# Block sums of the third weight on VectorE, attention slots beside key units, transposes one unit ahead

**Profiler page.** How to read it: one execution, slowest core, us unless ns; L and a number is a source line. 1 busy time by engine, 2 the same in 40 slices (tenths; PEclk the granted TensorE clock), 3 DMA queues, 4 the chain that set the end, 5 groups by cost and what they waited for, 6 DMA issues and landing times.

```text
span 2841.4 us, 39321 instructions; the slowest of 8 cores (2823.5 to 2841.4 us)
## 1 busy us (share of the span) xinstructions
PE 2645.7 (93%) x12838; PEld 1209.8 (43%) x12838; DVE 1597.5 (56%) x2163; ACT 1309.5 (46%) x2067; POOL 334.5 (12%) x212
## 2 busy tenths in 40 slices
PE   4999999998879998899999999989998999999998
PEld 2544444444334443444444443434343444444443
DVE  5400002554157768666666778887888744445564
ACT  3444442563155544566666576666666500001221
POOL 1000000000000001100000034343444300000000
PEclk9999999999989999999999999999999999999999
DMA  9778999796854432367655465656566472257664
GB/s 251 161 190 201 254 238 249 166 243 146 172 124 112 118 116 82 136 212 254 227 203 196 165 202 196 207 195 206 195 211 195 127 282 112 112 196 251 213 219 148
DMA packets 219199, 531.55 MB, mean 187 GB/s; under 512 B 50804, under 2 KB 143476, under 8 KB 184440
## 3 DMA queue, kind: packets, MB, share of 16 engines
q1 hardware_dynamic: 205464, 455.62, 49.1%
q0 software_dynamic: 13536, 73.41, 13.8%
HBM read 502.48 MB, written 85.20 MB: 207 GB/s over the span
## 4 chain that ended last, share of the span: by engine, by line
PE 69%; DVE 14%; issue 7%; DMA 5%; ACT 3%; DVEq 1%; ACTq 0%; POOL 0%; SPq 0%; POOLq 0%
PE pb L1477 25%; PE pb L1539 18%; PE pb L1372 13%; PE pb L1405 8%; PE pb L1430 4%; DVE raw L1003 2%; DVE raw L1142 2%; ACT ae L676 2%; DVE dt L1148 1%; DMA xs<-x 1%; DVE pb L928 1%; DVE hst L1216 1%; DVE sm L930 1%; DMA avg<-vscr 1%; DMA qkw<-wqk 1%
## 5 line engine op out<-in xcount | busy, mean ns | idle before, releaser
L1372 PE MATMUL pb<-XT,qkw 128*128 128x512 bf16 x2048 | 456.1, 382 | 7.4 <-DMA qkw<-wqk 7.4
L1477 PE MATMUL pb<-T2a,aform 128*128 128x512 bf16 x1408 | 340.9, 398 | 67.2 <-DVE dt L1148 66.2
L1539 PE MATMUL pb<-wf,hs 128*128 128x512 fp8e4 x1760 | 387.3, 380 | 2.7 <-DVE hs L1124 2.2
L1477 PE MATMUL pb<-T2b,aform 128*128 128x512 bf16 x1408 | 320.3, 380 | 5.9 <-DVE S1b L1033 5.9
L1372 PEld LDWEIGHTS pb<-XT,qkw 128*128 128x128 bf16 x2048 | 199.5, 99 | 242.3 <-issue 15.6
L910 DVE CAST K<-pb 128x512 bf16<-128x512 f32 x64 | 44.1, 690 | 424.0 <-PE pb L1372 424.0
L1539 PEld LDWEIGHTS pb<-wf,hs 128*128 128x128 bf16 x1760 | 172.5, 98 | 212.1 <-issue 6.0
L1477 PEld LDWEIGHTS pb<-T2a,aform 128*128 128x128 bf16 x1408 | 140.9, 101 | 256.4 <-issue 110.5
L668 ACT ACTIVATE gsl<-gsl 128x1024 f32<-128x1024 f32 x176 | 185.4, 1055 | 134.2 <-DMA gsl<-w 133.6
L1405 PE MATMUL pb<-wvb,XT 128*128 128x512 bf16 x1024 | 228.7, 385 | 14.2 <-ACT XT L660 14.2
L722 ACT ACTIVATE aform<-raw 128x1024 bf16<-128x1024 f32 x168 | 167.9, 1048 | 130.1 <-DVE raw L1003 126.9
(11 more groups left out here) (145 smaller groups left out, 3719.3 us busy)
## 6 DMA issues: line engine op xcount, KB each, us to landing
raw<-w SPq DMA_DIRECT2D x172, 1024.0 KB, 6.4
gsl<-w SPq DMA_DIRECT2D x176, 512.0 KB, 10.7
hb<-hscr SPq DMA_DIRECT2D x30, 1408.0 KB, 9.5
qkw<-wqk POOLq DMA_DIRECT2D x32, 1024.0 KB, 13.3
hscr<-hst SPq DMA_DIRECT2D x44, 512.0 KB, 3.5
wf<-w3f SPq DMA_DIRECT2D x14, 1408.0 KB, 9.1
y<-ob SPq DMA_DIRECT2D x32, 512.0 KB, 4.0
xs<-x POOLq DMA_DIRECT2D x14, 1024.0 KB, 18.3
```

Source lines behind the costliest of these rows:

```text
L1372: op = nc.tensor.matmul(pb[g % 3][:], qkw[jj % 3][:, k * 256 + h * 128:k * 256 + h * 128 + 128], XT[c][:, s * 8192 + k * 512:s * 8192 + k ...
L1477: op = nc.tensor.matmul(pb[b0 + bank][:], aform(s, form)[:, k * 128:k * 128 + 128], mov(k), start=(first and k == 0), stop=(k == 7), skip_ ...
L1539: op = nc.tensor.matmul(bank[:], sta(m), wf[form][:, 512 * m:512 * m + 512], start=(first and m == 0), stop=(m == NM - 1), skip_group_chec ...
```

**Starting point.**

| | us |
|---|---|
| time, median of 3 (2840.24 to 3117.74) | 2841.54 |
| profiled execution: its own time / its span on the slowest core | 2842.9 / 2841.4 |
| TensorE matmul busy | 2645.7 (93%) |
| VectorE busy | 1597.5 (56%) |
| ScalarE busy | 1309.5 (46%) |
| GpSimd busy | 334.5 (12%) |
| GpSimd's block sums, 22 of each of the five kinds, mean of the first kind | 2.115 each |
| TensorE idle in front of the products that wait for VectorE's `dt` | 66.2 |

**Reference program.**

```python
qkv = (x @ W_qkv).reshape(b, s, 3, 16, 128)
scores = jnp.einsum('bshd,bsHd->bshH', q, k) / sqrt(128)    # 16 x 16 per token
attn = jnp.einsum('bshH,bsHd->bshd', softmax(scores), v).reshape(b, s, 2048)
x = x + layernorm(attn @ W_out + b_out)

def quantize(w):
    gamma = mean(abs(w))
    return clip(round(w / (gamma + 1e-8)), -1, 1)

hidden = sigmoid(y @ quantize(w1).T) * (y @ quantize(w2).T)   # y = layernorm(x); 2048 -> 5632
x = x + layernorm(hidden @ quantize(w3).T)                    # 5632 -> 2048
```

**Patch.**

1. The five block sums per pair of row tiles of w3 go from GpSimd to VectorE, in the even FFN units 42 to 84: two behind the unit's second operation on PSUM, three behind the third.
2. The six attention slots that stood alone run beside the last six units of half 2. The first of them waits for 58 key evictions instead of 64. The first three partial units of the output projection (12 of 16 matmuls) then follow directly.
3. Transposes: two more PSUM banks, so that two row tiles are in flight; row tile 3 is transposed with row tile 2, and tiles 4 to 7 one unit earlier. The load of row tile 1 is issued second instead of after the constants.

```diff
+TN = {0: (0,), 1: (1,), 2: (2, 3), 3: (4,), 4: (5,), 5: (6,), 6: (7,)}
+TN.update({n: (n - 6,) for n in range(14, 22)})
...
         def sync_prog(e):
             e.dma_start(out=xs[0][:], in_=x_in[0:128, :]).then_inc(x0_ld[0], 16)
+            e.dma_start(out=xs[1][:], in_=x_in[128:256, :]).then_inc(x0_ld[1], 16)
...
-            e.dma_start(out=xs[1][:], in_=x_in[128:256, :]).then_inc(x0_ld[1], 16)
...
-                g_upto(128 + u + 3)
+                g_upto(128 + u + 3 if u < 63 else 191 + PRE)
+                if u - 64 in SC1 and SC1[u - 64] >= 2:
+                    vg_load(32 + SC1[u - 64])
...
-                        e.wait_ge(p_sum, 5 * m + i + 1)
+                        e.wait_ge(w3_sum_, 5 * m + i + 1)
...
-            for m in range(NM):                       # gpsimd_prog
-                e.wait_ge(raw_fr, FREED[("q", 2 * m + 1)])
...
-                nc.gpsimd.tensor_tensor(bsum[0][:], b12, b22, ALU.subtract, saturate=False).then_inc(p_sum, 1)
...
-                                         pbh[3 + q].rearrange("p (k t) -> p k t", k=8), AF.Copy).then_inc(t1_ev, 1)
+                                         pbh[3 + 2 * (i % 2) + q].rearrange("p (k t) -> p k t", k=8), AF.Copy).then_inc(t1_ev, 1)
...
             for u, (j, h, s) in enumerate(CU):        # scalar_prog; vector_prog and tensor_prog alike
                 attn_slot(SC0, u, 0)
+                if u >= 64 - PRE:
+                    attn_slot(SC1, u - 64, 32)
...
+            def block_sums(m, i0, i1):                # vector_prog
+                if i0 == 0:
+                    e.wait_ge(raw_fr, FREED[("q", 2 * m + 1)])
+                    if m >= 1:
+                        e.wait_ge(bs_st, 5 * 16 * m)
+                top, low = q8[2 * m % 3], q8[(2 * m + 1) % 3]
+                b11, b12, b21, b22 = top[:, 0:1024], top[:, 1024:2048], low[:, 0:1024], low[:, 1024:2048]
+                for i in range(i0, i1):
+                    p, r, op = ((b12, b22, ALU.subtract), (b11, b22, ALU.add), (b11, b12, ALU.add), (b21, b11, ALU.subtract),
+                                (b21, b22, ALU.add))[i]
+                    nc.vector.tensor_tensor(bsum[i][:], p, r, op, saturate=False).then_inc(w3_sum_, 1)
...
                 nc.vector.tensor_tensor(C22[:], Z[:], dt_[:], ALU.add).then_inc(f_d, 1)
+                if v >= 42 and v % 2 == 0 and v <= 84:
+                    block_sums((v - 42) // 2, 0, 2)
...
                 nc.vector.tensor_tensor(C22[:], W[:], C22[:], ALU.add).then_inc(f_d, 1)
+                if v >= 42 and v % 2 == 0 and v <= 84:
+                    block_sums((v - 42) // 2, 2, 5)
...
-                    if i >= 1:                        # t1_transpose
-                        e.wait_ge(t1_ev, 2 * (i - 1) + q + 1)
+                    if i >= 2:
+                        e.wait_ge(t1_ev, 2 * (i - 2) + q + 1)
...
-                    e.wait_ge(k_ev, 32 * (c + 1))     # scores
+                if b % 16 == 0:
+
+                    e.wait_ge(k_ev, 58 if n == 32 else 32 * (c + 1))
...
-            for k in range(-PRE, 64):                 # tensor_prog
+            for k in range(3):
+                wo_rows(k, 0, 12)
+            for k in range(64):
                 attn_slot(SC1, k, 32)
-                if k < 0:
-                    if 1 - PRE <= k <= 3 - PRE:
-                        wo_rows(k + PRE - 1, 0, 12)
-                    continue
```

More of the change, by code:

```diff
@@ L294, in build_program @@
         f_mul = S("f_mul")
+        w3_sum_ = S("w3_sum_")
         h_sum = S("h_sum")
@@ L324, in build_program @@
         o_ev = S("o_ev")
-        p_sum = S("p_sum")
         p_form = S("p_form")
@@ L414, in sync_prog @@
                     vg_load(33)
-                g_upto(128 + u + 3)
+                g_upto(128 + u + 3 if u < 63 else 191 + PRE)
+                if u - 64 in SC1 and SC1[u - 64] >= 2:
+                    vg_load(32 + SC1[u - 64])
             for k in range(-PRE, 64):
-                if k in SC1 and SC1[k] >= 2:
+                if k >= 0 and k in SC1:
                     vg_load(32 + SC1[k])
@@ L617, in gpsimd_prog @@
                 nc.gpsimd.tensor_tensor(blk(1, 0, h), blk(1, 0, h), blk(0, 0, h), ALU.subtract).then_inc(p_form, 1)
-            for m in range(NM):
-                e.wait_ge(raw_fr, FREED[("q", 2 * m + 1)])
[L621 to L624, removed]
-                nc.gpsimd.tensor_tensor(bsum[0][:], b12, b22, ALU.subtract, saturate=False).then_inc(p_sum, 1)
[L626 to L629, removed]
         def scalar_prog(e):
@@ L733, in scalar_prog @@
             for n in range(64):
-                if n < 8 or 14 <= n < 22:
-                    i = n if n < 8 else n - 6
+                for i in TN.get(n, ()):
                     t1_evict(i)
@@ L761, in scalar_prog @@
             for k in range(-PRE, 64):
-                attn_slot(SC1, k, 32)
                 if k < 0:
@@ L766, in scalar_prog @@
                     continue
+                attn_slot(SC1, k, 32)
                 if k >= 10 and k % 4 >= 2:
@@ L818, in scalar_prog @@
                         e.wait_ge(pl_st, 16 * (t - 2))
-                        e.wait_ge(p_sum, 5 * ((t - 3) // 2 + 1))
+                        e.wait_ge(w3_sum_, 5 * ((t - 3) // 2 + 1))
                     nc.scalar.activation(q8[t % 3][:], raw[r % 4][:], AF.Copy, bias=-MAGIC, saturate=False).then_inc(raw_fr, 1)
@@ L1065, in vector_prog @@
                     k_evict(1, u, j, h, s)
+                if u >= 64 - PRE:
+                    attn_slot(SC1, u - 64, 32)
+                    divided(32 + SC1[u - 64])
                 if u == 40:
                     gamma(0, 7)
-            for k in range(-PRE, 64):
+            for k in range(64):
                 attn_slot(SC1, k, 32)
-                if k < 0:
-                    divided(32 + SC1[k])
-                    continue
                 i = k // 4 - 1
@@ L1316, in t1_transpose @@
                 for q in range(2):
-                    if i >= 1:
-                        e.wait_ge(t1_ev, 2 * (i - 1) + q + 1)
+                    if i >= 2:
+                        e.wait_ge(t1_ev, 2 * (i - 2) + q + 1)
                     for k in range(8):
-                        op = nc.tensor.transpose(pbh[3 + q][:, 128 * k:128 * k + 128],
+                        op = nc.tensor.transpose(pbh[3 + 2 * (i % 2) + q][:, 128 * k:128 * k + 128],
                                                  t1[i % 2][:, 1024 * q + 128 * k:1024 * q + 128 * k + 128], ident[:])
@@ L1395, in tensor_prog @@
             for n, (b, i) in enumerate(AU):
[L1396 to L1399, removed]
+                for r in TN.get(n, ()):
+                    t1_transpose(r)
                 bank_free(e, n)
```

**Estimate beforehand.** The prediction took TensorE to bound the kernel, stalled in the FFN by VectorE's late difference. It summed 45 us (FFN), 12 (attention slots) and 9 (transposes) to 66 us, so 2775 us, range 2748 to 2808.

**Outcome.** The edit saved 2.8% of the run time.

The changed kernel took 2761.63 us, the median of four runs (2758.75 to 2763.64), against 2841.28 us before: a ratio of 0.972, 95% interval 0.9701 to 0.9739, so about 80 us less.

What follows compares the result with a forecast made beforehand.

Steps and rivals of the forecast that it cites:

- The cause: FFN: while GpSimd sums, VectorE's clips take 1.94 us instead of 1.22, so its difference comes too late for the fifth product.
- The size of the loss: FFN with GpSimd's block sums: 12.0 us a unit against 14.2, so 44 units lose roughly 84 to 90 us.
- The price of an fp8 sum: FFN, five sums every second unit on VectorE: estimated 1.2 us each, as fp8 probably lacks the bf16 forms' speed.
- the strongest rival: FFN: an fp8 sum costs VectorE GpSimd's 2.1 us, four units take nearly 60 us, total 2860 us; no separate chance given.
- The step that failed: FFN: VectorE needs 50.6 us per four units against TensorE's 48.2; about 52 remain, gaining 4 us in 11 groups, 45 us.
- Two small terms: Six slots under the last units before the output projection save perhaps 12 us; transposes ahead at the start return about 9.
- this load: Output projection: the second half of the output weight still has to land when slots move; no time given.

**Why the prediction was right, and where its sum was off.**

**The cause was right.** The main cause of the 80 us is that GpSimd's block sums no longer hold up VectorE in the FFN. With the sums moved to VectorE alone, the kernel took 2771 us against 2841; attention slots and transposes alone took about 2833. What was at work was the two engines running side by side, not the lateness of the sums: when GpSimd made as many additions beside the changed kernel, into a tile that no other engine reads, VectorE's clips of 128x2048 went from 1.22 back to 1.90 and 1.92 us and the kernel took 2860 to 2868 us. VectorE's gatings, the products with the sigmoid, rose from 0.68 to about 1 us there when both inputs were in SBUF, and stayed at 0.68 with one input in PSUM. So VectorE's `dt` was late, TensorE's fifth product stood waiting for it, 66.2 us in all before and 12.4 after, and right behind each of the ten waits of 5.06 to 5.43 us the granted clock was 0.50, the lower level of 1.2 GHz.

The Trainium skill, SBUF — State Buffer, section "Who interferes with whom", says that a VectorE instruction in a two-port mode contends with GpSimd, and that whichever of the two comes second blocks for the whole instruction of the other; that one with two SBUF inputs contends with a GpSimd instruction that reads SBUF; and that one with at most one SBUF input outside those modes doesn't contend. The trace agrees for the gatings: in one unit of the kernel before, two with both inputs in SBUF ended 0.54 and 0.55 us after the end of a GpSimd sum, and those from PSUM kept their 0.68 us. Two clips ended 1.08 us after the end of a sum. A clip has a single input, in SBUF, and that it runs in a two-port mode is inferred, not shown: it gets through 2048 columns in 1.14 us, where a gating takes 0.60 for 512. Which operation is held also hangs on when it comes: of two forms of 128x1024 in one unit, with operands alike, one began before the sums and took 0.68 us, and the other began during the first sum, took 2.50 and ended 0.55 after it.

**The size of the loss was right, though not its working.** The prediction put it at 84 to 90 us over 44 units, from 395 matmuls in 100 us with the sums and 465 without. At 56 matmuls a unit these two figures give 44 x (14.18 - 12.04) = 94 us. Over 1640 to 2180 us together the trace before has 2158 matmuls in 540 us, 14.0 us a unit, which gives 87. With GpSimd's sums cut to an eighth of their columns, and none on VectorE, the kernel took 2755 us, 86 less.

**The price of an fp8 sum was right:** 1.2 us was estimated, without a row to go by, and 1.22 measured. With that the strongest rival fell away, that a sum would cost VectorE the 2.1 us that it cost GpSimd, and the kernel would take 2860 us.

**The step that failed** is VectorE's need over four units. The prediction added up record lengths, the times that the profile gives for single operations, 24 of 0.69, eight of 1.22 and so on, to 50.6 us against TensorE's 48.2, made VectorE the limit, allowed some unevenness and came to 52; hence 45 us for the FFN. The changed kernel does 453 matmuls in 100 us, so four units take 4 x 12.36 = 49.4 us, of which VectorE is busy 94.67%, 46.8 us. The records overlap: VectorE's next instruction starts before the record of the one ahead has ended. In the changed kernel an operation of 128x512 with a record of 0.68 us is followed after 0.60, and a clip of 1.22 after 1.14 (rows in the last section).

The gain of the FFN's w1 and w2 units was 74 us, not 45, as VectorE still fitted beside TensorE. The 2.6 us between 52 and 49.4, eleven times, are the 29 us that were missing. What VectorE's sums still cost is the difference to the kernel with the narrow sums, 16 us.

**Two small terms were too large.** The attention slots beside the last key units were put at 12 us and the transposes ahead of their units at 9; together they are 10.4 us on the trace by the start of the FFN, and about 8 us as a kernel of their own. On the trace 3.4 us of this are reached by row tile 8, behind the first transposes, and 7.0 behind it; no run takes the two apart. The prediction also read seven units that lose 1.88 us each at the start; the trace before has six, and two that lose 1.44 and 1.43, 14.2 us in all. In both places TensorE now comes upon a load that has not yet landed. At the start row tile 8 landed late: VectorE waited 4.78 us for it, and TensorE then 4.20 for row tile 7, which VectorE normalises behind the statistics of tile 8. In the output projection TensorE waits 10.24 us for the second half of the weight, and then 6.33 us for an attention eviction. The prediction named this load, and did not put a time on it.

**The total** was 66 us forecast against 80 measured, 2775 against 2761.6, inside the range of 2748 to 2808: 29 us too little in the FFN, 11 too much in the two small terms, and 3 that the units of w3 gave back, which makes the 82 between the two profiled spans. That the total came so near owes something to luck, as the errors went opposite ways.

**What to carry to other kernels.**

An engine that is 12% busy over the span can still be the one that costs most, if its instructions hold up a fuller engine; look at the mean of the same operation in a stretch with and without it. Work can be worth moving to an already busy engine when the move ends such holding up: here VectorE took on 110 sums and its busy time on the page rose only from 1597.5 to 1606.2 us. To ask if an engine will fit, add up the distances from start to start, or the busy time of a stretch, and not the record lengths.

**What the hardware showed that was not expected.**

The holding up goes both ways. In the unit shown, GpSimd's fourth and fifth sums of the same size took 2.45 and 2.98 us beside VectorE's long operations, where its second took 2.01. Over all 22 pairs the median of the first is 2.06, that of the fourth 2.72 and that of the fifth 2.98.

A back-to-back VectorE operation of 128x512 has a record of 0.68 to 0.69 us but starts 0.60 us after the one ahead, and a clip with a record of 1.22 us is followed after 1.14. The changed kernel, VectorE's timeline:

```profile
1900.69 0.68 DVE L1223 TENSOR_TENSOR hst<-c,sig 128x512 bf16<-128x512 f32 x1
1901.29 0.68 DVE L1224 TENSOR_TENSOR hst<-pb,sig 128x512 bf16<-128x512 f32 x1
1901.89 0.68 DVE L1225 TENSOR_TENSOR hst<-pb,sig 128x512 bf16<-128x512 f32 x1
...
1903.08 1.22 DVE L998 TENSOR_SCALAR raw<-raw 128x2048 f32<-128x2048 f32 x1
1904.22 1.22 DVE L1149 TENSOR_SCALAR raw<-raw 128x2048 f32<-128x2048 f32 x1
```

Over the ten sums, eight clips and 42 shorter operations of four units that is 60 x 0.08 = 4.8 us, enough for the 50.6 - 46.8 = 3.8 us between the sum of records and the busy time; where an operation has to wait for the one ahead, there is a gap and no overlap. The Trainium skill, Perfetto Trace Analysis, section "Optimizing Scalar/DVE Operations", says that part of an instruction's profiled latency overlaps with the next instruction; the rows above agree, with 0.08 us each.
